# A layer's mixture of experts issued in one block with its slot attention

## The edit

`slot_attention` and `layer_1_experts` become `layer_1_branches`, one block. The experts run on 512 tokens at a time (four quarters, eight experts each, 32 steps). All expert weights are loaded once at the start of the block. Of the four PSUM slots the fourth is taken: one bank for the running sum of the experts, one for the hidden values; the routing uses the same two banks. The attention's ring has three slots. The chunk states are formed in place in `add`, without the array `S`; the first chunk's zero state becomes a product with zeros or is left out. The copies of the raw projections go from VectorE to ScalarE. `eg` (growths) lies in the place of `f` and is formed by a program of its own. The planned times are new. The diff, cut:

```diff
-    ring = Ring([core.slot[i][k] for i in BOTH for k in range(2)],
+    total, hidden_bank = core.slot[1][1][:, 0:BANK], core.slot[1][1][:, BANK:2 * BANK]
+    ring = Ring([core.slot[0][0], core.slot[0][1], core.slot[1][0]],
...
+        w1s, w2s = sb("w1s", [P, E, P + 1]), sb("w2s", [P, E, D])
+        cs = [sb(f"cs{i}", [P, BANK]) for i in range(HIDS)]
+        hid = [sb(f"hid{i}", [P, BANK]) for i in range(HIDS)]
...
+        routing = route(core, ctx, "l1_route", core.xn, a["F1_router"], None, "capped", E, comb_dram, CAP,
+                        turn_to=total[:, P:2 * P], logits_to=hidden_bank, counts_to=total)
...
+                for e in range(E):
+                    sp.dma_start(w1s[:, e, :], a["F1_w1"][e]).then_inc(expert_landed[e], 16)
+                    sp.dma_start(w2s[:, e, :], a["F1_w2"][e].rearrange("p f d -> p (f d)")).then_inc(expert_landed[e], 16)
...
+                def expert_rows():
+                    for j in range(STEPS):
+                        c, e = j // E, j % E
+                        yield step("cs", j)
...
+                        if j >= HIDS:
+                            sp.wait_ge(weighted, j - HIDS + 1)
+                        sp.dma_start(cs[j % HIDS][:, :], comb_dram[e, c * BANK:(c + 1) * BANK].partition_broadcast(P)).then_inc(cs_landed[j % HIDS], 16)
...
             @block.tensor
...
+                def choices():
+                    yield step("logits", 0)
+                    routing.logits(pe)
+                    yield step("count", 0)
+                    routing.counts(pe)
+                    yield step("turn", 0)
+                    routing.turn(pe)
+
+                def hidden():
+                    for j in range(STEPS):
+                        c, e = j // E, j % E
+                        yield step("hidden", j)
+                        if c == 0:
+                            pe.wait_ge(expert_landed[e], 32)
+                        if j:
+                            pe.wait_ge(hidden_read, j)
+                        else:
+                            pe.wait_ge(routing.logits_copied, 1)
+                        product(nc, hidden_bank, [(w1s[:, e, 0:P], core.xn[:, c * BANK:(c + 1) * BANK])]).then_inc(hidden_ready, 1)
+
+                def sums_of_experts():
+                    for j in range(STEPS):
+                        c, e = j // E, j % E
+                        if e == 0:
+                            yield step("b2", c)
...
+                            nc.tensor.matmul(total, b2s[:, :], comb[c % 2][:, :], start=True, stop=False, skip_group_check=True).then_inc(b2_added, 1)
+                        yield step("add", j)
+                        pe.wait_ge(weighted, j + 1)
+                        nc.tensor.matmul(total, w2s[:, e, :], hid[j % HIDS][:, :], start=False, stop=(e == E - 1), skip_group_check=True).then_inc(summed_up, 1)
...
             @block.scalar
...
+                def copy_raw(h):
+                    for p in range(GT // PAIR):
+                        yield pre("copy_raw", h, p)
+                        act.wait_ge(raw_ready[h], p + 1)
+                        nc.scalar.activation(raw[h][:, PAIR * p:PAIR * p + PAIR, :], ring.of("raw", h, p).rearrange("p (t x) -> p t x", x=BANK),
+                                             ACT.Identity).then_inc(raw_copied[h], 1)
...
+                def hidden():
+                    for j in range(STEPS):
+                        c, e = j // E, j % E
+                        yield step("relu", j)
+                        act.wait_ge(hidden_ready, j + 1)
+                        if j >= HIDS:
+                            act.wait_ge(summed_up, j - HIDS + 1)
+                        nc.scalar.activation(hid[j % HIDS][:, :], hidden_bank, ACT.Relu, bias=w1s[:, e, P:P + 1]).then_inc(hidden_read, 1)
...
             @block.vector
...
-                            for j in range(2):
-                                nc.vector.scalar_tensor_tensor(out=S[h][:, j, c + 1, :], in0=S[h][:, j, c, :],
-                                                               scalar=ends[h][:, j, c, 0:1], in1=add[h][:, j, c % 2, c // 2, :],
-                                                               op0=ALU.mult, op1=ALU.add).then_inc(S_step[h], 1)
+                            for j in range(2):
+                                nc.vector.scalar_tensor_tensor(out=add[h][:, j, c, :], in0=add[h][:, j, c - 1, :], scalar=ends[h][:, j, c, 0:1],
+                                                               in1=add[h][:, j, c, :], op0=ALU.mult, op1=ALU.add).then_inc(S_step[h], 1)
...
+                def weigh():
+                    for j in range(STEPS):
+                        yield step("weigh", j)
+                        dve.wait_ge(cs_landed[j % HIDS], 16 * (j // HIDS + 1))
+                        dve.wait_ge(hidden_read, j + 1)
+                        nc.vector.tensor_tensor(hid[j % HIDS][:, :], hid[j % HIDS][:, :], cs[j % HIDS][:, :], ALU.mult).then_inc(weighted, 1)
+
+                def join_experts():
+                    for c in range(QUARTERS):
+                        tokens = slice(c * BANK, (c + 1) * BANK)
+                        yield step("join", c)
+                        dve.wait_ge(summed_up, E * (c + 1))
+                        nc.vector.tensor_tensor(core.x[:, tokens], core.x[:, tokens], total, ALU.add).then_inc(experts_joined, 1)
...
-            slot_attention(core, a)
-        layer_1_experts(core, a, scratch)
+            layer_1_branches(core, a, scratch)
```

More of the change, by code:

```diff
@@ L1011, in rest, with counts, turn @@
         if kind == "capped":
-            pe.wait_ge(counted, 1)
-            nc.tensor.matmul(core.quad[1][:, 0:EP], core.mean_w[:, :], load[:, :], start=True, stop=True).then_inc(counts_ready, 1)
+            counts(pe)
+        turn(pe)
+    def counts(pe):
+        pe.wait_ge(counted, 1)
+        nc.tensor.matmul(counts_to, core.mean_w[:, :], load[:, :], start=True, stop=True).then_inc(counts_ready, 1)
+    def turn(pe):
         pe.wait_ge(comb_ready, 1)
@@ L1268 @@
 GATE = 0.125
-PLAN_TILE_PERIOD = 5.6
+PLAN_TILE_PERIOD = 6.6
 PLAN_HALF = {
[L1272 to L1302, removed]
@@ new lines @@
+    "raw": ((-1081.249, -1077.137, -1042.271, -1024.881), (-1011.753, -941.228, -773.834, -752.792)),
+    "copy_raw": ((-1075.619, -1037.111, -970.597, -922.579), (-711.412, -622.755, -601.399, -519.594)),
+    "q": ((-475.959,), (451.442,)),
+    "q_silu": ((-172.152,), (588.372,)),
+    "k": ((-326.269,), (583.701,)),
+    "kt_silu": ((-126.114,), (703.013,)),
+    "abs": ((-878.111,), (-516.284,)),
+    "exp": ((-725.621,), (-409.285,)),
+    "ln": ((-674.441,), (-217.181,)),
+    "f": ((-925.510,), (-654.044,)),
@@ new lines @@
+    "expf": ((-588.789,), (43.256,)),
+    "s": ((-887.741,), (-81.622,)),
+    "D": ((-714.095, -640.152, -317.000, -294.344), (-249.299, 133.889, 490.244, 533.240)),
+    "decays": ((-556.237, -351.939, -94.621, -14.229), (-66.260, 511.555, 656.344, 668.213)),
+    "eg": ((-381.908, -343.173, -118.829, 45.012), (55.472, 548.470, 686.294, 691.310)),
+    "weights": ((-692.871, -671.130, -211.073, -102.260), (-74.956, 121.898, 490.122, 561.874)),
+    "ends": ((-644.216,), (-219.247,)),
+    "decay_ends": ((-272.821,), (125.503,)),
@@ new lines @@
+    "add": ((-129.287, -108.606), (665.011, 676.767)),
+    "copy_add": ((421.957, 453.205), (764.074, 794.772)),
+    "states": ((-57.796, -18.779, 171.653, 263.587), (652.682, 702.699, 710.536, 745.507)),
+    "scale": ((334.169,), (750.775,)),
+    "Skt": ((625.370,), (1350.808,)),
+    "copy_Skt": ((709.734,), (1295.597,)),
+    "square": ((1352.872,), (1411.883,)),
+    "mean": ((1421.698,), (1491.541,)),
+    "log": ((2544.424,), (3617.117,)),
+    "rstd": ((3341.839,), (4064.410,)),
+    "scaled": ((3612.555,), (4066.440,)),
@@ L1303 @@
+    "out": ((4071.457,), (5267.780,)),
+    "join": ((4089.228,), (4246.270,)),
+    "k_silu": ((-180.112,), (171.365,)),
 }
 PLAN_TILE = {
[L1305 to L1316, removed]
-}
@@ L1319, in slot_attention @@
-def slot_attention(core, a):
+    "A": (704.440, 1365.757),
+    "mask_A": (651.820, 1450.125),
+    "L": (710.156, 1370.819),
+    "lg": (658.341, 1456.286),
+    "soft": (805.839, 1338.538),
+    "norm": (659.343, 1459.812),
+    "T": (717.401, 1378.542),
+    "copy_T": (809.914, 1344.911),
+    "B": (718.082, 1380.008),
+    "mask_B": (665.065, 1464.168),
+    "O": (723.357, 1384.516),
+    "copy_O": (814.259, 1350.264),
+}
+PLAN_EXPERT = {
+    "hidden": (-986.666, -848.766, -723.734, -624.912, -407.809, -325.502, -258.983, -133.205, -80.466, 302.035, 474.836, 531.890, 625.094, 661.711,
+        711.318, 718.337, 738.819, 766.229, 822.014, 1225.173, 1360.244, 1373.418, 1381.800, 1402.399, 1418.613, 1428.896, 2604.976, 3173.687,
+        3563.369, 4059.409, 4177.355, 4298.075),
+    "relu": (-732.131, -624.941, -552.867, -304.909, -180.719, -129.717, -79.314, 141.992, 193.548, 521.253, 624.829, 697.552, 707.962, 735.468,
```

(113 more changed lines are left out.)

91 lines of the change are left out of this document (60 added, 31 removed).

## The computation

```python
xn = _layernorm(x)
x = x + _L1_attn_ref(xn, ...) + _L1_ffn_ref(xn, ...)

# attention: gated slots, H=4 heads, M=64 slots
q, k, v = swish(x @ Wq), swish(x @ Wk), x @ Wv
f = log_sigmoid(x @ Wf) / 8; s = 1 - exp(f)
def step(carry, inp):
    hk = hk * exp(f_t) + k_t * s_t
    p = softmax(q_t * scale @ hk)
    hv = hv * exp(f_t) + s_t * v_t
    return (hk, hv), p @ hv
o = o * rsqrt(mean(o * o) + 1e-5) * g_norm_w
return o @ Wo

# feed-forward: 8 experts, top 2, an expert over its capacity drops out
comb = zeros(T, E) with the two top softmax weights of each token
comb = comb * (counts <= cap)
h = relu(einsum('th,ehf->tef', x, W1) + b1)
y = einsum('teh,ehf->tef', h, W2) + b2
out = einsum('te,tef->tf', comb, y)
```

## Where the time went without the edit

| what | value |
|---|---|
| median of 3 runs | 1892.32 us (1891.79 to 1894.85) |
| the profiled execution's own time | 1893.32 us |
| its span in the profile | 1891.6 us |
| mean granted clock of TensorE | 0.947 |
| PE busy | 1695.2 us (90%) |
| VectorE busy | 1322.0 us (70%) |
| ScalarE busy | 1216.5 us (64%) |
| GpSimd busy | 109.2 us (6%) |

### Profiler output for the unedited kernel

One profiled execution on the slowest core, in us unless ns is written; L12 is line 12 of the kernel. 1 busy time (PEld: TensorE's weight loads), 2 busy tenths in 40 slices (PEclk: granted clock), 3 DMA queues, 4 the chain that ended last, 5 costly groups with the idle time before them and its releaser, 6 DMA issues. The chain is left out here.

```text
span 1891.6 us, 19576 instructions
## 1 busy us (share of the span) xinstructions
PE 1695.2 (90%) x6952; PEld 706.7 (37%) x6960; DVE 1322.0 (70%) x1793; ACT 1216.5 (64%) x1515; POOL 109.2 (6%) x158
## 2 busy tenths in 40 slices
PE   4599999999999999987898689887898989897898
PEld 2133333333333333323343367533333334333565
DVE  4677777777777777722232488522899999996897
ACT  2488888888888888881233482223786766772663
POOL 1000111111111111120000000000000000000000
PEclk8799999999999999997899799888999999999999
DMA  3400101010000000000230000032244544441000
GB/s 105 124 6 12 23 12 23 12 23 12 23 12 23 12 6 12 1 1 13 78 108 28 10 2 2 7 132 75 83 142 146 173 154 141 156 156 44 13 1 23
DMA packets 44631, 100.75 MB, mean 53 GB/s; under 512 B 7311, under 2 KB 20718, under 8 KB 42204
## 3 DMA queue, kind: packets, MB, share of 16 engines
q1 hardware_dynamic: 44538, 99.54, 16.3%
HBM read 91.55 MB, written 7.87 MB: 53 GB/s over the span
## 5 line engine op out<-in xcount | busy, mean ns | idle before, releaser
L727 DVE TENSOR_REDUCE best<-quad 128x2 f32<-128x1024 f32 x256 | 309.8, 1222 | 130.4 <-PE quad L517 127.9
L641 ACT ACTIVATE weights<-quad 128x1024 f32<-128x1024 f32 x256 | 255.4, 1027 | 28.8 <-PE quad L542 28.4
L1206 ACT ACTIVATE e_hid<-quad,e_w1s 128x1024 f32<-128x1024 f32 x48 | 53.5, 1114 | 136.7 <-PE quad L108 136.7
L2220 ACT ACTIVATE l_hid<-quad,l_w1s 128x512 f32<-128x512 f32 x112 | 74.8, 686 | 99.9 <-PE quad L108 99.3
L559 PE MATMUL quad<-weights,values 128*32 128x512 f32 x1024 | 136.4, 605 | 0.4 <-ACT weights L641 0.4
L1222 DVE TENSOR_TENSOR e_hid<-e_hid,e_cs 128x1024 f32<-128x1024 f32 x48 | 57.9, 1224 | 111.5 <-ACT e_hid L1206 70.1
L2082 PE MATMUL quad<-l_st,ident 128*128 128x512 f32 x256 | 119.5, 594 | 6.1 <-DVE l_st L2286 6.1
L108 PE MATMUL quad<-xn,l_w1s 128*128 128x512 f32 x224 | 113.1, 620 | 12.0 <-DMA l_w2s<-in_F_w 8.4
L2128 PE MATMUL quad<-l_hid,l_w2s 128*128 128x512 f32 x224 | 109.8, 625 | 13.8 <-DVE l_hid L2317 13.8
L108 PE MATMUL quad<-q,wf 128*128 128x512 f32 x256 | 121.5, 606 | 0.7 <-DVE mk L698 0.3
L108 PE MATMUL quad<-hid,wf 128*128 128x512 f32 x256 | 116.6, 599 | 0.0
(11 more groups left out here) (379 smaller groups left out, 2984.2 us busy)
## 6 DMA issues: line engine op xcount, KB each, us to landing
e_cs<-comb SPq DMA_DIRECT2D x16, 1024.0 KB, 4.9
l_bs<-xd_dram SPq DMA_DIRECT2D x32, 512.0 KB, 5.2
l_c_rows<-xd_dram SPq DMA_DIRECT2D x32, 512.0 KB, 5.1
l_cs<-comb SPq DMA_DIRECT2D x28, 512.0 KB, 4.7
wf<-in_L_f SPq DMA_DIRECT2D x16, 256.0 KB, 2.6
l_w1s<-in_F_w SPq DMA_DIRECT2D x28, 129.0 KB, 2.1
l_w2s<-in_F_w SPq DMA_DIRECT2D x28, 128.0 KB, 2.2
q_dram<-part SPq DMA_DIRECT2D x12, 256.0 KB, 3.5
```

The source lines that it names most:

```text
L641: nc.scalar.activation(weights[p % BUFS][:, slot, :, :].rearrange("p a t -> p (a t)"), doubles.of("weigh", m, i), ACT.Exp, scale=scale).th ...
L727: nc.vector.tensor_reduce(heads[:, :, slot, qt, c], doubles.of("search", m, i).rearrange("p (a t) -> p a t", a=2), AX.X, ALU.max).then_inc ...
```

## A guess before measuring

TensorE was taken to bound the layer, its work unchanged: 22 us around the experts' products plus 19 us idle in the attention make 41 us hideable; a fifth lost leaves 33 us saved, 1,859 us, range 1,842 to 1,878 us.

## Timing with the edit

The edit saved 1.3% of the run time.

The changed kernel takes 1869.07 us (median of 4 runs, 1860.79 to 1870.5) against 1892.26 us before (4 runs): a ratio of 0.9866, 95% interval 0.9846 to 0.9886, so 23.2 us less, where 33 us were forecast. Three of the four runs lie at 1868.61 us and above, one at 1860.79 us. The profiled execution took 1868.61 us; its span is 1866.9 us, 24.7 us under the span of before.

The account below looks back on a forecast made before the run.

Parts of the forecast that it names:

- overlap: In the layer, the change keeps TensorE's work but puts the experts' products where TensorE waits; 33 us saved.
- 22 us of the experts' start and drain: Behind the attention: 91.1 us less 55 for 32 products, 7 for routing and 7 for bias leaves about 22 us hideable.
- 19 us of idle time in the attention: TensorE's idle time of 3.2 + 8.8 + 6.9 us in three stretches of the attention, to be filled.
- 41 us: Saving of a perfect packing in the layer: 22 us around the experts' products plus 19 us idle in the attention.
- a fifth of it: Share of the 41 us estimated lost to ScalarE's added copies and relus, one PSUM buffer fewer and the serial tail.
- The feared way to a slower end: Attention tiles: three buffers make the period 5.75 us, 23 us more; serial expert steps lose about 12 us net: 1,904 us.
- the 17 us that four gave it: Attention tiles: at 4.3 us per tile, four PSUM buffers give each 17 us from first product to copied output.
- The raw copies: Preparation: eight copies, 9.7 us on VectorE, move to ScalarE, its busiest engine; counted among the losses.

## Afterwards

### Why the prediction was right, and why three tenths of its gain did not come

The forecast was 33 us (1,859 us); 23.2 us came (1869.07 us against 1892.26 us, inside the range of 1,842 to 1,878 us). Below, the layer's block is the time from the start of the norm ahead of the layer to the start of the next norm, and a step is one expert on 512 tokens, 32 in all.

**Main cause, as forecast: overlap.** The prediction said that the change takes no work off TensorE but puts the experts' products where TensorE waits. So it is: in the layer TensorE's idle time went from 38.2 to 14.8 us, its busy time only from 205.8 to 202.5 us. With the same new kernel, but routing and expert steps planned behind the attention, the time was 1924.6 us, 55.5 us over the 1869.07 us with both branches at once; everything else in the change (weights resident, steps of 512 tokens, states in place, copies on ScalarE, three slots, the attention's new order) together made the kernel 32 us slower than the 1892.75 us of before in the same comparison. The experts alone took 89.0 us in it, against 89.8 us before.

**What had to overlap.** The prediction counted 22 us of the experts' start and drain and 19 us of idle time in the attention. The start is the smaller part: with the routing early and only the 32 steps behind, the kernel took 1916.1 us, 8.5 us less than with everything behind. The 47 us from there to 1869.07 us come from running the steps among the attention's products, where they add 22 us to a stretch of 209.8 us, instead of 74 us in a row behind it.

**What the prediction did not see: overlap also pays in clock.** It took TensorE's work as fixed and priced idle time alone. Against the changed kernel, the kernel with the 32 steps behind the attention left TensorE idle for 27.0 us more and busy for 24.9 us more, with the same work at a granted clock of 0.84 over the layer instead of 0.92. So about half of what the steps' overlap earns is work that runs faster.

**Nor that the attention got slower by itself.** With nothing overlapped, the attention needs 201.0 us in the new kernel and needed 168.6 us before. Of these 32.4 us, 14.3 us lie between its eighth tile and its ninth, which follow at 21.9 us where it was 7.6 us: the new order lets the first half's tiles run dry before the second half's states are formed. The first tile comes 9.8 us later; which part of the change does that was not separated. The experts fill these gaps in the changed kernel, so they cost little there, but the overlap first has to pay them back: 55.5 us earned, 32 us returned.

**The term that was too small.** The prediction took 41 us as hideable and a fifth of it, 8 us, as lost. The 41 us were nearly right (38.2 us of idle time), but 14.8 us stay idle: 5.2 us is the wait for the first weights, 4.7 us lie in the tiles, 2.7 us before the next norm and 2.2 us in the preparation. So 23.4 us of idle time were filled, not 33. The other terms that make up the 24.7 us between the two profiled executions were not in the forecast: 3.2 us less of TensorE's busy time, 0.8 us gained ahead of the block and 2.7 us lost behind it. That they nearly cancel is luck. About half of the 2.7 us is the next norm's first products, which began at the lower clock (6.75 us, against 5.37 us before, and 3.67 us in three of the experiments).

**Time that the clock still holds.** Behind each of two groups of products of only four columns the granted clock fell from 1.00 (2.4 GHz) to 0.50 (1.2 GHz) for some 6 us, in a preparation where TensorE was busy for 68.1 of 69.4 us. With these products made over 64 columns the clock stayed at 1.00 there, the layer's block shrank from 231.9 to 225.2 us, and the kernel took 1859.4 us. The kernel before has the same products; behind its first group the clock stayed at 1.00, behind its second it was 0.79 over 8 us. So the fall does not follow them everywhere, and what else decides it is not shown.

**The feared way to a slower end did not happen.** The prediction's strongest counter-case was a tile period of 5.75 us with three PSUM buffers. The period without expert work between the tiles is 4.46 us, against 4.19 us with four in the second half and 3.97 us in the first: at most 0.27 x 8 + 0.49 x 8 = 6.1 us in all. At that pace three buffers give a tile 13.4 us, so it did not need the 17 us that four gave it.

**The raw copies.** The prediction put them among the losses, since ScalarE was the busiest engine of the preparation. With the copies back on VectorE the kernel took 1863.4 us, which the changed kernel's own runs (1860.79 to 1870.5 us) do not exclude, and its block was 3.3 us shorter; a shorter stretch at the lower clock accounts for 3.4 us. So the engine of the copies itself is not shown to cost or to gain anything while TensorE is the bound.

In both kernels the granted clock is 0.50 after the wait for the layer's first weights (9.7 us of idle time in the changed kernel) and 1.00 later in dense work. The Trainium skill's page "TensorE: Matmul & The Clock Gate" (section "Part 1: The HAM clock gate") says that TensorE's clock is halved by default and that activity releases it. The traces agree in these places.

### What to carry to other kernels

Two branches that share a bounding engine gain by the idle time of that engine, and a plan for both together may spend idle time freely, so long as the other branch fills it: judge the order of one branch only together with the other. Price such a merge by the bounding engine's idle time, stage by stage, and then look at that engine's clock: here nearly half of what the overlap earned was the same work at a higher clock, and a stretch of very narrow products still cost time in the products behind it. Where an instruction takes the same time at sixteen times the width, as here, making it wider can be worth trying.

### What the runs showed of the hardware that was not expected

- Thirty-two float32 products of four columns took 3.63 us and of 64 columns 3.68 us. Behind the narrow ones the granted clock fell to 0.50 although TensorE's timeline shows no wait in them or behind them; behind the wide ones it stayed at 1.00. How far it falls is not fixed: over the same 8 us it was 0.64 in the changed kernel and 0.79 with the raw copies on VectorE, and behind the same narrow products of the kernel before it was 1.00 once and 0.79 once.
- About the same 1,820 instructions of the layer kept TensorE busy for 202.5 us with both branches at once (granted clock 0.92) and for 227.4 us with the expert steps in a row behind the attention (0.84).
- An expert product of about 1 us between two tiles delayed the next tile by 0.41 us (4.46 to 4.87 us). Without it TensorE waited 0.24 us for VectorE's mask in a tile.
- ScalarE copied 128x1024 float32 from PSUM in 1.03 us, VectorE in 1.22 us.
